# Shorter beginning, rows of 48 and reciprocals on 128x16 in a two-layer attention and MLP kernel

### What is the reference?

```python
# layer 0, layer 1 is the same without a mask, and divides after the softmax
attn = jnp.einsum('bhnd,bhmd->bhnm', q, k) * scale
mask = padding_mask[:, None, :] & padding_mask[:, :, None]
attn = jnp.where(mask[:, None, :, :], attn, -1000000000.0)
attn = jax.nn.softmax(attn, axis=-1)
out = jnp.einsum('bhnm,bhmd->bhnd', attn, v)
x = x + gate_msa[:, None, :] * (out @ proj_w.T + proj_b)
h = _modulate(_layernorm(x), shift_mlp, scale_mlp)
x = x + gate_mlp[:, None, :] * fc2(gelu(fc1(h)))
```

### Which lines change?

- The mask row is no longer spread over DRAM. The slots of K are filled with ones once, the mask rows go straight into the slots, and each load of K or Q moves 48 rows instead of 51 or 49.
- The first plan is reordered: three splits are VectorE's, ScalarE's queue issues half of their stores, the second loads of weights and x start later, and `mod 1`, `rows`, `v` and three `qk` jobs are put between the first steps of `sm`. GpSimd makes the mask and `vq`. Two products of the identity (`warm`) stand in the beginning, one each.
- LEAD goes from 13 to 15, LATE from 6 to 12. `mput` moves from ScalarE's queue to SyncE's, and one step later after `mstore`; `mT` has one buffer instead of two.
- The sums of an item come as 128x16 (`rec`), VectorE takes 32 reciprocals of that shape instead of 16 of 128x512, and SyncE stores them to DRAM, waits, and loads them spread over the 16 channels. `onorm` of a pair stands seven steps later.

```diff
...
+SHARED = ((0, 4), (0, 0), (0, 5))
 STORES = 16 * len(Q_ROWS) * 2
 TILES = P // HALF
 PAIRS = HG // TILES
 BANKS = 7
 LAG = 2
 DEEP = 3
-LATE = DEEP + 3
-LEAD = 13
+LATE = 12
+LEAD = 15
+WARM = (1, 1)
 VW = HD + 1
 CW = 32
+QR = QW // CW
...
-        return [("mstore", *e[1:]) for e in max_rows(step)] + [("mput", *e[1:]) for e in max_rows(step - 1)]
-    plan += [("stats", 0, 0, 0), ("silu",), ("stats", 0, 0, 1), ("xn", 0, 0, 0)]
+        return [("mstore", *e[1:]) for e in max_rows(step)] + [("mput", *e[1:]) for e in max_rows(step - 2)]
+    plan += [("warm", 0), ("stats", 0, 0, 0), ("silu",), ("stats", 0, 0, 1), ("xn", 0, 0, 0)]
     add("mod", 0)
     for cc in range(CC):
         add("lnT", 0, 0, 0, cc)
-    plan += [("quarter",), ("xn", 0, 0, 1)]
+    plan.append(("xn", 0, 0, 1))
+    add("qk", 0, 4)
     add("qk", 0, 0)
-    add("qk", 0, 4)
     for cc in range(CC):
         add("lnT", 0, 0, 1, cc)
-    plan.append(("mask",))
+    plan += [("second", 4), ("second", 0)]
     add("qk", 0, 5)
-    plan += [("kload", 0, 0), ("qload", 0, 0), ("kload", 0, 1), ("qload", 0, 1)]
-    add("mod", 1)
-    add("qk", 0, 2)
-    add("qk", 0, 6)
-    add("qk", 0, 7)
-    plan += [("kload", 0, 2), ("qload", 0, 2), ("kload", 0, 3), ("qload", 0, 3)]
-    side = [e for n in range(2) for b in range(B) for _, es in job("rows", n, b) for e in es]
+    plan.append(("second", 5))
+    plan += [("warm", 1), ("kload", 0, 0), ("qload", 0, 0), ("kload", 0, 1), ("qload", 0, 1), ("mask",)]
+    side = [e for j in (6, 7, 2) for _, es in job("qk", 0, j) for e in es]
+    side += [("kload", 0, 2), ("qload", 0, 2), ("kload", 0, 3), ("qload", 0, 3)]
+    side += [e for tp in range(4) for _, es in job("v", 0, tp) for e in es]
+    side += [e for _, es in job("mod", 1) for e in es]
+    side += [e for n in range(2) for b in range(B) for _, es in job("rows", n, b) for e in es]
...
         if now > KT and s == DEEP - 2:
             plan.append(("ocopy", *divmod(now // KT - 1, ITEMS)))
-        if now > 2 * KT and s == DEEP + 1 and now // KT % 2 == 0:
-            pu, pi = divmod(now // KT - 1, ITEMS)
+        if now > KT and s == KT - 2:
+            plan.append(("orec", *divmod(now // KT - 1, ITEMS)))
+        if now > KT and s == KT - 1:
+            plan.append(("oput", *divmod(now // KT - 1, ITEMS)))
+        if now > 2 * KT and s == 3 and now // KT % 2 == 1:
+            pu, pi = divmod(now // KT - 2, ITEMS)
             plan.append(("onorm", pu, *divmod(pi // 2, CC)))
...
 def splitter(e):
-    return "dve" if e[1:] in ((0, 4), (0, 5)) else "pool"
+    return "dve" if e[1:] in SHARED else "pool"
...
+            def store_mask():
+                sp.wait_ge(mask_done, 2)
                 sp.dma_start(mask_rows, mk).then_inc(mask_stored, 16)
-                sp.wait_ge(mask_stored, 16)
-                for b in range(B):
-                    sp.dma_start(k_rows[b, :, ROW_MASK, :, :], mask_rows[b:b + 1, 1:2, :].to_broadcast([GROUPS, HG, N])).then_inc(mask_set, 16)
-                    for r in range(ROW_MAX, ROWS):
-                        sp.dma_start(k_rows[b, :, r, :, :], mask_rows[2:3, 0:1, :].to_broadcast([GROUPS, HG, N])).then_inc(mask_set, 16)
-                    for qh in range(QH):
-                        sp.dma_start(q_rows[b, qh, :, ROW_MASK, :, :],
-                                     mask_rows[b:b + 1, 0:1, qh * QW:(qh + 1) * QW].to_broadcast([GROUPS, HG, QW])).then_inc(mask_set, 16)
+            def load_more():
+                sp.dma_start(wada[:, :, 2 * C:6 * C], ada[:, :, 2 * C:6 * C]).then_inc(ada_in[1], 16)
+                sp.dma_start(wg, WgT.rearrange("(k p) n -> p k n", p=P)).then_inc(ada_in[1], 16)
+                sp.dma_start(wb, WbT.rearrange("(k p) n -> p k n", p=P)).then_inc(ada_in[1], 16)
+                load_x(1, 0)
+                load_x(1, 1)
...
+                for half in range(1 if (u, j) in SHARED else 2):
+                    g = 2 * cc + half
+                    for block_, part in enumerate((Q_ROWS, K_ROWS)[side]):
+                        at = slice(block_ * HD, (block_ + 1) * HD)
                         dst = q_rows[u % 2, th, g, at, :, :] if side == 0 else k_rows[u % 2, g, at, :, th * 512:(th + 1) * 512]
...
             def load_keys(u, g):
                 wait_stored(("qk", u, 5 + g // 2 * 2))
-                sp.wait_ge(mask_set, masks(u))
                 read_scores(u - 1, g + GROUPS)
+                if u == 0:
+                    sp.wait_ge(ones_set[g], 1)
                 for t in range(TILES):
-                    sp.dma_start(kd[g][t * HALF:t * HALF + ROWS, :, :].rearrange("p h n -> p (h n)"),
+                    sp.dma_start(kd[g][t * HALF:t * HALF + ROW_MASK, :, :].rearrange("p h n -> p (h n)"),
                                  k_rows[u % 2, g, :, t * PAIRS:(t + 1) * PAIRS, :].rearrange("r h n -> r (h n)")).then_inc(k_loaded[g], 16)
+                if u <= B:
+                    sp.wait_ge(mask_stored, 16)
+                    sp.dma_start(kd[g][ROW_MASK:P:HALF, :, :], mask_rows[u:u + 1, 1:2, :].to_broadcast([TILES, PAIRS, N])).then_inc(k_loaded[g], 16)
             def load_queries(u, i):
                 qh, g = divmod(i, GROUPS)
                 wait_stored(("qk", u, g // 2 * 2 + qh))
-                sp.wait_ge(mask_set, masks(u))
                 read_scores(*divmod(item(u, i) - GROUPS, ITEMS))
                 for t in range(TILES):
-                    sp.dma_start(qd[g][t * HALF:t * HALF + ROW_MAX, :, :].rearrange("p h n -> p (h n)"),
+                    sp.dma_start(qd[g][t * HALF:t * HALF + ROW_MASK, :, :].rearrange("p h n -> p (h n)"),
                                  q_rows[u % 2, qh, g, :, t * PAIRS:(t + 1) * PAIRS, :].rearrange("r h n -> r (h n)")).then_inc(q_loaded[g], 16)
+                if u < B:
+                    sp.dma_start(qd[g][ROW_MASK:P:HALF, :, :],
+                                 mask_rows[u:u + 1, 0:1, qh * QW:(qh + 1) * QW].to_broadcast([TILES, PAIRS, QW])).then_inc(q_loaded[g], 16)
+            def put_maxima(u, i):
+                n = item(u, i)
+                k = n % 2
+                sp.wait_ge(mrow_stored[k], 16 * (n // 2 + 1))
+                for t in range(TILES):
+                    row_ = t * HALF + ROW_MAX
+                    dst = qd[i % GROUPS][row_:row_ + PARTS, :, :].rearrange("r h q -> r (h q)")
+                    src = max_rows[k, t * PARTS * PAIRS * TQ:(t + 1) * PARTS * PAIRS * TQ, :].rearrange("(r c) q -> r (c q)", r=PARTS)
+                    sp.dma_start(dst, src).then_inc(mrow_in[k], 16)
...
                 wide = 2 * QW
                 for h in range(HG):
+                    sums = bass.AP(oraw, (h * CW + HD) * wide + n % 2 * QW, [[wide, 1], [QR, CW], [1, QR]])
+                    sp.dma_start(rec[h * CW:(h + 1) * CW, n % 2, :], sums).then_inc(sums_in[n % 2], 16)
+                for h in range(HG):
                     d = slice(at + h * HD, at + (h + 1) * HD)
-                    sp.dma_start(oT[d, cc, qh * QW:(qh + 1) * QW], oraw[h * CW:h * CW + HD, n % 2, :]).then_inc(o_copied[n % 2], 16)
-                    sums = bass.AP(oraw, (h * CW + HD) * wide + n % 2 * QW, [[wide, 1], [0, HD], [1, QW]])
-                    sp.dma_start(osum[d, n // 2 % 2, :], sums).then_inc(o_copied[n % 2], 16)
+                    sp.dma_start(oT[d, cc, qh * QW:(qh + 1) * QW], oraw[h * CW:h * CW + HD, n % 2, :]).then_inc(o_copied[n % 4], 16)
+            def spread_sums(u, i):
+                n = item(u, i)
+                k, at = n % 2, i % 2 * HALF
+                sp.wait_ge(rec_done, n + 1)
+                sp.dma_start(sum_rows[k].rearrange("h (p q) -> (h p) q", p=CW), rec[:, k, :]).then_inc(rec_stored[k], 16)
+                sp.wait_ge(rec_stored[k], 16 * (n // 2 + 1))
+                src = sum_rows[k].rearrange("h (o q) -> h o q", o=1).to_broadcast([HG, HD, QW])
+                sp.dma_start(osum[at:at + HALF, n // 2 % 2, :], src).then_inc(sums_out[n % 4], 16)
...
+            def warm(e):
+                if e[1] == 0:
+                    pe.wait_ge(identity_done, 1)
+                for _ in range(WARM[e[1]]):
+                    mm = pe.matmul(acc[:, 0:P], idf[:, :], idf[:, :], start=True, stop=True)
+                mm.then_inc(warmed, 1)
...
-            def mput(e):
-                n = item(e[1], e[2])
-                k = n % 2
-                act.wait_ge(mrow_stored[k], 16 * (n // 2 + 1))
-                for t in range(TILES):
-                    row_ = t * HALF + ROW_MAX
-                    dst = qs[e[2] % GROUPS][row_:row_ + PARTS, :, :].rearrange("r h q -> r (h q)").bitcast(F32)
-                    src = max_rows[k, t * PARTS * PAIRS * TQ:(t + 1) * PARTS * PAIRS * TQ, :].rearrange("(r c) q -> r (c q)", r=PARTS)
-                    act.dma_start(dst, src).then_inc(mrow_in[k], 16)
+                act.dma_start(dst, mT[:, :]).then_inc(mrow_stored[k], 16)
+            def second(j):
+                n = counts[("qk", 0, j)]
+                k = (n - 1) % 2
```

(116 more changed lines are left out.)

27 lines of the change are left out of this document (7 added, 20 removed).

### What does the profiler show before the change?

One profiled execution on the slowest core, in us unless ns is written; L12 is line 12 of the kernel. 1 busy time (PEld: TensorE's weight loads), 2 busy tenths in 40 slices (PEclk: granted clock), 3 DMA queues, 4 the chain that ended last, 5 costly groups with the idle time before them and its releaser, 6 DMA issues.

```text
span 1175.1 us, 16047 instructions
## 1 busy us (share of the span) xinstructions
PE 969.1 (82%) x5168; PEld 412.6 (35%) x5168; DVE 842.2 (72%) x1452; ACT 653.1 (56%) x1266; POOL 222.1 (19%) x303
## 2 busy tenths in 40 slices
PE   6182788989989889998999879998967878898992
PEld 4041332334444244443444334444323223232321
DVE  4085786796677777778767776677858876988943
ACT  1000566564666657766576655765745555756790
POOL 2110332102221232214122032221311000010011
PEclk9685799897989999999899898999989887888996
DMA  8443037410111341014211143100342211111021
GB/s 271 115 122 124 3 79 231 93 25 11 44 53 52 76 97 24 16 25 112 67 37 28 48 108 78 25 8 19 78 107 52 68 45 35 25 42 25 12 37 27
DMA packets 43723, 74.77 MB, mean 64 GB/s; under 512 B 13205, under 2 KB 20759, under 8 KB 42007
## 3 DMA queue, kind: packets, MB, share of 16 engines
q1 hardware_dynamic: 37014, 70.97, 24.2%
q10 hardware_dynamic: 6628, 2.77, 0.9%
HBM read 37.51 MB, written 28.47 MB: 56 GB/s over the span
## 4 chain that ended last, share of the span: by engine, by line
PE 49%; DMA 13%; DVE 13%; issue 9%; ACT 7%; SPq 4%; POOL 3%; ACTq 1%; POOLq 0%; DVEq 0%
PE acc L739 14%; DMA max_rows<-mT 9%; PE single L723 9%; PE single L709 9%; DVE mx L1043 6%; ACT prob L853 5%; PE single L777 4%; PE single L764 4%; PE single L683 3%; DVE osum L1065 2%; SPq L570 2%; DMA q_rows<-parts 2%; PE single L751 2%; PE single L695 2%; PE single L673 1%
## 5 line engine op out<-in xcount | busy, mean ns | idle before, releaser
L1043 DVE TENSOR_REDUCE mx<-single 128x1 f32<-128x512 f32 x1024 | 645.2, 684 | 246.0 <-PE single L709 240.8
L853 ACT ACTIVATE prob<-single 128x512 f32<-128x512 f32 x1024 | 539.6, 607 | 382.7 <-PE single L723 335.0
L709 PE MATMUL single<-ks,qs 49*128 49x512 f32 x1024 | 240.3, 464 | 107.0 <-ACT prob L853 65.7
L723 PE MATMUL single<-qs,ks 51*128 51x512 f32 x1024 | 259.9, 507 | 58.5 <-DVE mx L1043 41.9
L739 PE MATMUL acc<-prob,va 128*17 128x512 f32 x2048 | 293.2, 646 | 2.8 <-ACT oraw L860 1.5
L723 PEld LDWEIGHTS single<-qs,ks 51*128 51x128 f32 x1024 | 102.6, 196 | 369.4 <-issue 131.9
L709 PEld LDWEIGHTS single<-ks,qs 49*128 49x128 f32 x1024 | 106.2, 201 | 179.8 <-ACT prob L853 106.2
L1065 DVE RECIPROCAL osum<-osum 128x512 f32<-128x512 f32 x16 | 53.5, 3345 | 28.5 <-DMA osum<-oraw 28.5
L683 PE MATMUL single<-hT,wqkv 128*128 128x512 f32 x128 | 66.3, 652 | 2.5 <-ACT hT L814 2.4
L777 PE MATMUL single<-wfc,ge 128*128 128x256 f32 x256 | 64.8, 397 | 0.4
L739 PEld LDWEIGHTS acc<-prob,va 128*17 128x17 f32 x2048 | 34.5, 97 | 87.1 <-issue 53.1
(11 more groups left out here) (76 smaller groups left out, 509.5 us busy)
## 6 DMA issues: line engine op xcount, KB each, us to landing
ks<-k_rows SPq DMA_DIRECT2D x32, 408.0 KB
qs<-q_rows SPq DMA_DIRECT2D x64, 196.0 KB
q_rows<-parts SPq DMA_DIRECT2D x96, 128.0 KB, 2.8
k_rows<-parts SPq DMA_DIRECT2D x96, 128.0 KB, 2.4
oT<-oraw SPq DMA_DIRECT2D x128, 32.0 KB, 2.3
osum<-oraw SPq DMA_DIRECT2D x128, 32.0 KB, 2.5
xs<-in_x SPq DMA_DIRECT2D x4, 512.0 KB, 11.0
out<-xn SPq DMA_DIRECT2D x16, 128.0 KB, 1.8
```

What stands on the lines that cost most here:

```text
L709: mm = pe.matmul(to[t], qs[g][rows, h, qt * P:(qt + 1) * P], ks[g][rows, h, kh * 512:(kh + 1) * 512], start=True, stop=True)
L723: mm = pe.matmul(to[t], ks[g][rows, h, s * P:(s + 1) * P], qs[g][rows, h, :], start=True, stop=True)
L853: act.activation(prob[:, step % DEEP, h * TILES + t, :], banks(e)[t], ACT.Exp).then_inc(exp_done, 1)
L1043: dve.tensor_reduce(mx[:, item(u, i) % 2, t, h * TQ + qt, kh:kh + 1], banks(e)[t], AX.X, ALU.max).then_inc(mx_out, 1)
```

### What were the times without the change?

| what | value |
|---|---|
| time, median of 3 runs | 1168.41 us (1167.92 to 1176.93) |
| the profiled execution | 1177.03 us, span 1175.1 us |
| busy: TensorE, VectorE, ScalarE, GpSimd | 969.1, 842.2, 653.1, 222.1 us |
| mean granted clock of TensorE | 0.903 of full speed |
| first product of `sm` (L709) starts | 61.03 us |
| mean busy share of TensorE, 120 to 1175 us | 86% (910.11 us) |
| granted clock, 500 to 600 us, 900 to 1000 us | 0.97, 0.83 |

### What happened to the run time?

Run time went down by 7.6%.

The kernel after takes 1082.86 us (median of 4 runs, 1080.72 to 1085.6) against 1172.67 us of the kernel before in the same session: a ratio of 0.9236, with a 95% interval of 0.9181 to 0.9292. Some executions of a kernel are slower at a lower granted clock: medians here are of all executions, ratios and their intervals of the others alone.

A forecast was written before the change was run, and what follows sets the result against it. The prediction took a chain of small DMAs to bound the beginning, and in the steady part saw ScalarE waiting for stores with TensorE 86% busy. Beginning, ScalarE's wait, reciprocals and end: 1168 - 20 - 30 - 12 + 2 = 1108 us, range 1075 to 1145.

The forecast's parts named there:

- ScalarE's wait, 30 us: Steady part: SyncE takes over ScalarE's ten waits (47.4 us) for the store of the maxima; 30 us won.
- the danger: Each of 32 items: SyncE's ordered waits delay maxima 3 us, 96 us in all, 1204 us; slower by over 1%: 0.03.
- beginning, 20 us: Beginning, a chain of small DMAs: fewer mask broadcasts, shorter stores and loads, and filled idle time win 20 us.
- reciprocals, 12 us: VectorE: tiles of 1/32 the width save about 47 us of its time; only 12 us counted, for stalls passed on.
- The end: Kernel's end: one reciprocal of 3.3 us less, a store and a load some 2.5 us each more; about 2 us lost.

### Why the time fell as forecast, and for other reasons than forecast

The forecast was 1108 us, between 1075 and 1145, and the kernel after takes 1082.86 us: the right way and in the range, with 90 us won where 60 were forecast. In part that is luck. The prediction had shorter loads only as some 8 us of the beginning, gave 30 us to a step that costs time, and gave the reciprocals less than a third of what they are worth.

**The main cause is the row count of the loads of K and Q.** In the kernel before they moved 51 and 49 rows; after, 48. Splitting the loads of the kernel before into 48 rows and the rest, with all else unchanged, gave 1112.84 us, 0.9511 of the time before (0.9409 to 0.9614); the whole change has a ratio of 0.9236. In the kernel after, splitting the same loads into 34 and 14 or 35 and 13 rows cost 64.3 us (1082.86 to 1147.14 us). Both splits issue twice the DMAs, so the number of issues is not the cause. The trace shows how: with loads of 51 and 49 rows in flight 0.31 to 0.40 of the 16 DMA engines are busy, and at the end of the load of 51 rows 0.18; beside loads of 48 rows all of them are (1.00 and 1.06), and beside the loads split into 34 and 14 rows the share ends at 0.13. The Trainium skill, on the page "DMA: Bandwidth & Descriptors", section "Why a DMA increments its semaphore by 16 and not by 1", says that a DMA is spread over the largest number of engines up to 16 that divides the size of its outermost dimension. By that rule 51 rows go over 3 engines, 49 over 7, 48 over 16 and 34 over 2, and the shares measured agree: 3 of 16 is 0.19, where 0.18 was measured, 2 of 16 is 0.125, where 0.13 was, and 7 of 16 is 0.44, near the 0.40 with both loads in flight.

**What stood in the way was a small store beside the big load.** The maxima of each item go to DRAM (16 KB) and back before the exponentials can begin. In the kernel before, ScalarE, which issued the load of the maxima, waited 47.4 us in ten places for this store, and in the beginning the first store took 14.42 us. With loads of 48 rows, in a kernel in which nothing else had changed, these waits fell to 2.0 us, and the first load of the maxima went out 2.04 us behind its store. Both tests of the row count put the time in the same places: of the 58.9 us won in the kernel before by its last copy of `acc` (the output of an item), 18.9 stand before the first copy and 24.1 in items 20 to 24; of the 66.5 us lost in the kernel after, 24.2 and 28.1.

**The step "ScalarE's wait, 30 us" failed in its mechanism.** The prediction held that the load of the maxima gains by going to SyncE's queue, where a wait blocks no exponential. Done alone in the kernel before, this gave nothing (1176.95 us against 1170.89): TensorE then waited 51.1 us for the load. Undone in the kernel after, it made that 20.5 us faster (1062.35 us): SyncE's queue holds stores and sums that wait for GpSimd and VectorE, and the first load of the maxima went out at 93.7 us there, at 82.2 us from ScalarE; the third went out 19.5 us behind its store there, 7.3 us from ScalarE. The move is a loss that the change carries. Loads of 48 rows alone, with the load of the maxima left on ScalarE's queue, took ScalarE's waits from 47.4 to 2.0 us. The prediction had named the danger, that SyncE waits in order and brings the maxima late, but took it for the way to a slower kernel, at 96 us; it was real, at 20.5 us.

**The step "beginning, 20 us" was right in its sum and wrong in its parts.** The first transposed scores came 19.9 us earlier (115.97 to 96.06 us). The prediction gave 8.4 us to the missing broadcasts of the mask, about 8 us to shorter stores and loads, and about 5 us to filled idle time, which is 21.4 us, and called it 20. (It had all engines idle during the first store of the maxima; VectorE was still busy 3.0 of the 10 us from 100 to 110 us.) The kernel before with loads of 48 rows alone, which keeps the broadcasts of the mask, had its first copy of `acc` at 139.1 us, the kernel after at 139.3 us, the kernel before at 158.0 us. So the loads can account for all of it: the new order, which brings the first product of the maxima from 54.0 to 43.8 us, gains nothing more at that point, and with the loads split into 34 and 14 or 35 and 13 rows the new order has its first copy at 163.5 us, later than before. The two more steps of maxima that LEAD 15 asks for are not what hides a gain: with LEAD 13 the kernel after has its first copy at 141.5 us.

**The step "reciprocals, 12 us" was sized too small.** Putting the 16 wide reciprocals back into the kernel after, with their old DMAs of the sums and the old place of the multiplication, cost 42.2 us (1125.01 us), beside 45.8 us of VectorE's time that they take more (53.5 us against 7.7 us). The prediction argued from VectorE's total of 197.0 us of waits for TensorE. But slack in one stage does not pay for another: from 880 to 1000 us VectorE is busy 95% in the kernel after, and 15.9 us of the loss stand in the items from 884 to 998 us; the rest is spread over the earlier ones. That the width of the reciprocal makes the loss, and not the DMAs or the place put back with it, was not shown. And 42.2 us is what it is worth with the other parts in place: in the kernel before VectorE was busy only 78% from 880 to 1000 us (93.02 of 120 us), and its wide reciprocals were not replaced there.

**The end.** The prediction took 2 us as lost by the longer way of the last sums. From the last copy of `acc` to the first product behind it took 12.6 us before (1147.55 to 1160.18) and 12.7 us after (1052.16 to 1064.89): no loss.

**What the parts are worth together.** They do not add up. Undoing one part of the kernel after costs 64.3 us (rows), 42.2 us (reciprocals) or 27.9 us (LEAD 13 instead of 15) and gains 20.5 us (queue of the load of the maxima). The longer lead with the later load made the kernel before slower (1199.49 us, ratio 1.0196): the store then often goes out together with the slow loads, and ScalarE waited 61.3 us for it. With loads of 48 rows in place this wait was gone, but the lead was still not faster (1124.78 us, against 1112.84 us without it). Why the lead pays only in the kernel after was not settled. Its narrow reciprocals, which leave VectorE time to run ahead, are a possible reason that was only argued. Another is SyncE's queue: the lead hides some of the lateness that it gives the load of the maxima. With LEAD 13 TensorE's products waited 34.1 us for that load instead of 17.6; in the kernel before with loads of 48 rows, which issues it from ScalarE, they waited 1.4 us, so there was little to hide. LATE, the single buffer of the transposed maxima, the new order of the beginning and the later multiplication were not run alone.

### What carries over to other kernels?

Look at the DMA share beside each large transfer, not at its mean: here 0.18 to 0.40 instead of 1 while large loads were in flight was the mark of a row count that left engines out, and splitting 51 rows into 48 and 3 was worth more (4.9%) than any other part that was tested. A small transfer on a critical round trip can pay for the slow one beside it, and moving its wait to another queue only moved the wait. When an engine is nearly always busy in a stage (95% here), do not set its time there against the slack that the total shows.

### What the hardware did that was not expected

- The number of rows alone, 51 and 49 against 48 at nearly the same bytes, took the DMA share beside the loads from between 0.18 and 0.40 to 1.00 and 1.06. Splitting the loads made the kernel before 5% faster (48 rows and the rest) and the kernel after 6% slower (34 and 14 or 35 and 13 rows).
- In the kernel before with the longer lead, the load that needs a 16 KB store went out 17.8 us behind it (716.05 to 733.89 us) beside loads of 51 and 49 rows and, later, stores of parts. In the kernel after, beside loads of 48 rows, it went out 7.2 us behind it (607.79 to 615.00 us).
- TensorE's busy time for the same products fell by 33.1 us with the mean granted clock going from 0.903 to 0.941. In the kernel before the granted clock was 0.50 (1.2 GHz) from 40 to 60 us, where no product ran, 0.72 from 60 to 70 us and 1.00 (2.4 GHz) from 70 to 80 us, where TensorE was busy more than 8 of each 10 us.
